# Attention scores and row maxima with one half of the TensorE array's rows for each head

## The chip, the cores and the metric

The kernel is one program on all 8 NeuronCores of one Trainium2 chip. Each core handles one batch element's every fourth query (512 of 2048 tokens), and no data pass between cores. The metric is the device time in microseconds (us) of the slowest core. Within a core, TensorE (PE in the profile; PEld are its weight loads) multiplies matrices, VectorE (DVE), ScalarE (ACT) and GpSimd (POOL) do the rest, and SyncE (SP) issues nearly all DMAs.

## The reference, cut to what matters

Four blocks follow one another on x of shape (2, 2048, 256): causal attention with 16 heads of 16 features, a mixture of 8 experts plus a shared one, a gated layer, and the same experts again.

```
qkv = sn_dense(layernorm(x), W_qkv, u_qkv, sigma_qkv)      # weights divided by a spectral norm
q, k, v = split_heads(qkv)                                 # 16 heads of 16
att = einsum('bhqd,bhkd->bhqk', q, k) * 16 ** -0.5
att = softmax(where(causal, att, -big))
x = x + sn_dense(einsum('bhqk,bhkd->bhqd', att, v), W_proj, ...)
x = x + ffn(layernorm(x)); x = x + gate(layernorm(x)); x = x + ffn(layernorm(x))
```

## The kernel before

**Three stages.** In the prologue the tokens are normalised, transposed and projected in five portions of 512 (`SEQ`: keys 0, the queries, keys 1 to 3). Then come four groups of four heads of attention, and then 40 expert units (up to the end), where TensorE multiplies nearly without a pause.

**Split numbers.** Keys and queries are kept as a high part and a low part (both in the fast 32-bit type), and a product is high*high + high*low + low*high. They are written to DRAM (`store_split`, L460 to L465, `k_s` and `q_s`) and read back in the layout that the matmuls want, with features on partitions. Two heads share one 32-row block: `kp` has, for each pair of heads, rows 0 to 31 (high), 32 to 63 (low), 64 to 95 (high again), and two constant rows, 96 and 97. The queries of one head fill only that head's 16 of each 32 rows in `qp`; the other head's 16 rows hold zeros, so that one contraction over 97 or 98 rows gives one head's scores. POOL empties the query tiles and writes row 96 (`empty_queries`, L575 to L581). There are three query tiles (`RING = 3`), so the fourth group's queries are loaded when the first group's scores are done.

**Maxima and scores.** Each score is computed twice. First `max_item` (L929 to L950) multiplies 128 queries by 512 keys into one of three PSUM banks (`ring`), DVE reduces that bank to a maximum (`take_max`; a masked form on the diagonal, L1273, a plain one elsewhere, L1276), and after 40 such banks of a group a transpose ("turn") turns the maxima into row 97 of `qp` (`transposed_max`, L735, with a DMA on ACT's queue). Then `scores` (L952 to L972) multiplies 128 keys by up to 512 queries with 98 rows, the maximum being subtracted by the last row. A step k is one block of 128 keys of one group, 16 steps a group. A step has four score matmuls: r = 0 and 1 are the two pairs of heads, s = 0 and 1 the two heads of a pair. ACT takes the exponentials (L764, L769), POOL masks the diagonal block (L630), and two steps later `values` (L974) multiplies them by the values, for which each head has its own 32 of the array's columns.

**What sets the order.** All queues are written out by hand. `STREAM` is the list of all maxima, in each group by (query block, key block, head), the head changing fastest. 49 items are done ahead of the first score (`PROLOGUE`), some between the projections (`EARLY`), eight of them each followed by a piece of the spectral norm's product (`SIG_BACK`, L920). The others are spread over the steps of the first three groups (`SLOTS`): 41 in each of groups 0 and 1, 33 in group 2, none in group 3. In a step PE has this order: scores r = 0, one maximum, scores r = 1, one maximum, values of two steps before, the other maxima. PE takes its instructions in order. A maximum waits until DVE has emptied the bank of three items before. For the longer steps (j < `JOINED` = 8 of 16) scores r wait for the exponential of the same r of the step before, for the others, of which one step's four results fill two banks together, for that of two steps before.

```
to = ps2[j % 2][:, r, s * MINW:(s + 1) * MINW] if j >= JOINED else ps2[r][:, s, c0:CH]
mm = pe.matmul(to, kp[0:ROWS, HPG // 2 * g + r, j * P:(j + 1) * P],
               qp[g % RING][0:ROWS, query_place(2 * r + s), c0:CH], start=True, stop=True)
```

Of the kernel before, what the change touches and what calls it, by code (L numbers as in the profile page):

```python
# [6 lines left out]
P = 128  # L7
# [3 lines left out]
QN = N // CPB  # L11
# [25 lines left out]
PAIR = 2 * HD  # L37
PROW = 3 * PAIR
MROW = PROW + 1
ROWS = MROW + 1  # L40
Q_PARTS = (0, 0, 1)
K_PARTS = (0, 1, 0)
# [85 lines left out]
def query_place(h):  # L128

    return h % 2 * (HPG // 2) + h // 2  # L130


def heads(s):
    return slice(s * HPG // 2, (s + 1) * HPG // 2)
# [43 lines left out]
def build(nc, xk_in, xq_in, krow_in, live_in, wqkv_in, uqkv_in, sqkv_in, wproj_in, uproj_in, sproj_in,  # L178
# [6 lines left out]
    k_s = nc.dram_tensor("k_split", [2, D, N], f32, kind="Internal").ap()  # L185
    q_s = nc.dram_tensor("q_split", [2, D, QN], f32, kind="Internal").ap()
# [3 lines left out]
    with ctx:  # L190
# [90 lines left out]
        sb("first_queries", [P, HPG, QN], f32r, sig)  # L281
# [4 lines left out]
        qp = [sb(f"qp{i}", [P, HPG, QN], f32r, quer) for i in range(RING)]  # L286
# [73 lines left out]
        s_qzero = sem("s_qzero")  # L360
# [51 lines left out]
        def _(sp):  # L412
# [22 lines left out]
            sp.dma_start(kp[PROW:ROWS, :, :].bitcast(f32), row_s[:, None, :].to_broadcast([2, NPAIR, N])).then_inc(s_krow, 16)  # L435
# [10 lines left out]
            def load_queries(g):  # L446
                sp.wait_ge(s_qzero, 2 * min(g, RING - 1) + 2)
                for s in range(2):
                    for n, part_ in enumerate(Q_PARTS):
                        src = q_s[part_, g * HPG * HD:(g + 1) * HPG * HD, :].rearrange("(r s f) t -> s f r t", s=2, f=HD)[s]  # L450
                        r0 = PAIR * n + HD * s
                        sp.dma_start(qp[g % RING][r0:r0 + HD, heads(s), :].bitcast(f32), src).then_inc(s_ql[g], 16)

            def load_keys(g, cols, done):
                rows, pairs = slice(g * HPG * HD, (g + 1) * HPG * HD), slice(g * HPG // 2, (g + 1) * HPG // 2)
                for n, part_ in enumerate(K_PARTS):
                    src = k_s[part_, rows, cols].rearrange("(r q) t -> q r t", q=PAIR)
                    sp.dma_start(kp[PAIR * n:PAIR * (n + 1), pairs, cols].bitcast(f32), src).then_inc(done, 16)

            def store_split(i):  # L460
# [3 lines left out]
                to = q_s[:, ms, :] if c == "q" else k_s[:, ms, c * CH:(c + 1) * CH]  # L464
                sp.dma_start(to.rearrange("h p t -> p h t"), kst[i % KST][:, :, :].bitcast(f32)).then_inc(s_kst[i % KST], 16)  # L465
# [42 lines left out]
            sp.wait_ge(s_m[0], 16)  # L508
# [1110 lines left out]
```

## Time and profile before

| | |
|---|---|
| time, median of 3 runs | 421.21 us (420.22 to 422.55) |
| the profiled execution's own time | 422.28 us |
| its span (the slowest core; the others 414.1 to 418.9) | 420.6 us |
| busy: PE / PEld / DVE / ACT / POOL | 386.0 / 315.4 / 274.5 / 215.5 / 148.3 us |
| mean granted TensorE clock, both dies | 0.960 and 0.961 |

The span runs from the first to the last instruction. A PE row counts the whole latency of a matmul, and neighbours overlap; how fast PE goes is seen from the distance of their starts. The two levels of TensorE's clock, 1.2 and 2.4 GHz, show as a granted clock of 0.50 and 1.00.

### The profile page before, as it was taken

Reading aid. Unit: us, or ns where it says so; the run is one execution under the profiler, and the core shown is the slowest. Engines: PE = TensorE matmul, PEld = TensorE weight load, DVE = VectorE, ACT = ScalarE, POOL = GpSimd, SP = SyncE. Lnnn points to the kernel's source line nnn. Section 1 sums busy time; section 2 is a strip of 40 time slices with the busy share of each in tenths; the row PEclk is TensorE's granted clock in tenths of the full one; section 3 lists DMA queues with packets and bytes.
Section 4 is the critical chain, followed back from the end, with each engine's and each line's share of the span. In section 5 each row is a group of like instructions: output and inputs, shape, how many; then the busy total and the mean of one; then the engine's idle time right before and its main releaser. Section 6 shows DMA issues by size and latency. Waiting matters only on the chain.

```text
span 420.6 us, 7562 instructions; the slowest of 8 cores (414.1 to 420.6 us)
## 1 busy us (share of the span) xinstructions
PE 386.0 (92%) x2838; PEld 315.4 (75%) x2838; DVE 274.5 (65%) x660; ACT 215.5 (51%) x381; POOL 148.3 (35%) x213
## 2 busy tenths in 40 slices
PE   0683999999999999999989799999999999999996
PEld 0462878755565565565669799999998999999995
DVE  2863577788879889845365885475864769554443
ACT  1674251027758758768847544535545463443331
POOL 3474034032432452451456840032242314323231
PEclk9998798559999999999989899999999999999999
DMA  7747728539902002022044000000000000000000
GB/s 180 195 113 200 190 87 219 107 109 206 208 22 95 1 2 79 1 67 86 2 125 190 2 2 2 0 2 2 0 2 2 1 2 2 2 0 26 2 0 25
DMA packets 13735, 26.87 MB, mean 64 GB/s; under 512 B 3035, under 2 KB 7476, under 8 KB 13108
## 3 DMA queue, kind: packets, MB, share of 16 engines
q1 hardware_dynamic: 13572, 26.37, 23.3%
q8 instruction: 22, 0.36, 0.4%
q14 instruction: 13, 0.11, 0.1%
q10 hardware_dynamic: 128, 0.03, 0.0%
HBM read 20.56 MB, written 5.78 MB: 63 GB/s over the span
## 4 chain that ended last, share of the span: by engine, by line
PE 72%; DVE 13%; DMA 6%; ACT 5%; issue 3%; SPq 1%; POOL 0%; DVEq 0%; ACTq 0%
PE bank L949 11%; PE ps L967 10%; PE ps L854 8%; PE ps L855 8%; PE ps L856 8%; PE bank L984 7%; PE bank L854 5%; PE bank L855 5%; PE bank L856 5%; DMA k_split<-kst 2%; ACT pr L769 2%; DMA xs<-xk_in 2%; DMA q_split<-kst 1%; DVE stats L1185 1%; DVE bank L1273 1%
## 5 line engine op out<-in xcount | busy, mean ns | idle before, releaser
L854 PE MATMUL ps<-xtf,whi 128*128 128x256 f32 x320 | 91.6, 286 | 0.3 <-DVE hf L1516 0.3
L855 PE MATMUL ps<-xtf,whi 128*128 128x256 f32 x320 | 91.0, 284 | 0.0
L856 PE MATMUL ps<-xtf,w_lo 128*128 128x256 f32 x320 | 90.9, 284 | 0.0
L663 POOL TENSOR_TENSOR hh<-hf,hh 128x512 fp32r<-128x512 f32 x30 | 39.4, 1312 | 118.3 <-ACT hh L830 118.3
L949 PE MATMUL bank<-kp,qp 97*128 97x512 f32 x160 | 69.6, 470 | 8.9 <-DMA qp<-q_split 7.2
L1276 DVE TENSOR_REDUCE part<-bank 128x1 f32<-128x512 f32 x96 | 61.9, 685 | 12.7 <-PE bank L949 12.4
L769 ACT ACTIVATE pr<-ps,exp_scale 128x1024 f32<-128x1024 f32 (+7 forms) x64 | 55.7, 924 | 17.7 <-PE ps L967 17.3
L967 PE MATMUL ps<-qp,kp 98*128 98x256 f32 (+8 forms) x256 | 63.0, 339 | 0.7 <-ACT pr L769 0.5
L854 PEld LDWEIGHTS ps<-xtf,whi 128*128 128x128 f32 x320 | 61.9, 193 | 0.8 <-DVE hf L1516 0.7
L855 PEld LDWEIGHTS ps<-xtf,whi 128*128 128x128 f32 x320 | 61.9, 194 | 0.0
L856 PEld LDWEIGHTS ps<-xtf,w_lo 128*128 128x128 f32 x320 | 61.8, 193 | 0.0
L1516 DVE SCALAR_TENSOR_TENSOR hf<-ps,b,sil 128x256 f32<-128x256 f32 x80 | 35.0, 478 | 39.2 <-PE ps L856 26.2
L830 ACT ACTIVATE hh<-hf 128x512 fp32r<-128x512 f32 x40 | 25.3, 632 | 65.9 <-DVE hf L1516 65.9
L967 PEld LDWEIGHTS ps<-qp,kp 98*128 98x128 f32 x256 | 43.7, 193 | 20.0 <-issue 8.1
L949 PEld LDWEIGHTS bank<-kp,qp 97*128 97x128 f32 x160 | 32.4, 210 | 29.8 <-DVE part L1276 10.8
L1273 DVE CUSTOM_DVE_ANT_0 bank<-bank,mask_max 128x512 f32<-128x512 f32 x64 | 43.2, 712 | 9.5 <-PE bank L949 9.1
L1435 DVE SCALAR_TENSOR_TENSOR x<-bank,gate,x 128x256 f32<-128x256 f32 x80 | 34.9, 478 | 20.9 <-PE bank L856 20.8
L572 POOL TENSOR_TENSOR w_lo<-w_raw,whi 128x256 fp32r<-128x256 f32 x60 | 44.5, 758 | 10.7 <-ACT whi L684 10.5
L630 POOL TENSOR_SCALAR_AFFINE_SELECT pr<-pr 128x128 f32<-128x128 f32 x64 | 21.0, 329 | 76.6 <-ACT pr L769 56.6
L854 PE MATMUL bank<-whi,hh 128*128 128x256 f32 x160 | 46.9, 293 | 0.4 <-DVE x L1435 0.4
L820 ACT ACTIVATE sil<-ps,b 128x256 f32<-128x256 f32 x80 | 33.3, 467 | 26.4 <-PE ps L856 26.2
L855 PE MATMUL bank<-w_lo,hh 128*128 128x256 f32 x160 | 45.5, 285 | 0.0
(201 smaller groups left out, 659.7 us busy)
## 6 DMA issues: line engine op xcount, KB each, us to landing
w_raw<-wffn_in SPq DMA_DIRECT2D x10, 768.0 KB, 5.8
kp<-k_split SPq DMA_DIRECT2D x9, 512.0 KB, 13.0
k_split<-kst SPq DMA_DIRECT2D x8, 512.0 KB, 6.1
xs<-xk_in SPq DMA_DIRECT2D x4, 512.0 KB, 8.4
kp<-k_split SPq DMA_DIRECT2D x12, 128.0 KB, 3.6
qp<-q_split SPq DMA_DIRECT2D x24, 64.0 KB, 4.3
q_split<-kst SPq DMA_DIRECT2D x2, 512.0 KB, 5.7
wq<-wqkv_in SPq DMA_DIRECT2D x3, 256.0 KB, 8.0
```

What stands on the lines that cost most here:

```text
L572: pool.tensor_tensor(piece_of(wlo, wd_lo, piece), piece_of(wraw, wd_raw, piece), piece_of(whi, wd_hi, piece).bitcast(f32), ALU.subtract).t ...
L663: pool.tensor_tensor(hh[u % HRING][1][:, :, :], hf[u % 2][:, :, :], hh[u % HRING][0][:, :, :].bitcast(f32), ALU.subtract).then_inc(s_hlo, 1)
L769: act.activation(pr[k % PRING][:, 2 * r:2 * r + 2, w0:CH], ps2[r][:, :, w0:CH], ACT.Exp, scale=exp_scale[:, 0:1]).then_inc(s_ex2, 1)
L854: pe.matmul(out_ap, lh, rh, start=start, stop=False)
L855: pe.matmul(out_ap, lh, rl, start=False, stop=False)
L856: return pe.matmul(out_ap, ll, rh, start=False, stop=stop)
L949: pe.matmul(psum[:, :], qp[g % RING][0:MROW, query_place(h), s * P:(s + 1) * P], kp[0:MROW, (HPG * g + h) // 2, c * CH:(c + 1) * CH], star ...
L967: mm = pe.matmul(to, kp[0:ROWS, HPG // 2 * g + r, j * P:(j + 1) * P], qp[g % RING][0:ROWS, query_place(2 * r + s), c0:CH], start=True, sto ...
L1273: dve.tensor_tensor_reduce(out=ring[i % RING][:, :], in0=ring[i % RING][:, :], in1=mask_max[:, :], scale=1.0, scalar=-3e38, op0=ALU.add, o ...
L1276: dve.tensor_reduce(part[g % 2][:, h, s, c:c + 1], ring[i % RING][:, :], AX.X, ALU.max).then_inc(s_mx, 1)
L1435: i = dve.scalar_tensor_tensor(xs_, py[u % 2][:, t * D:(t + 1) * D], gate[ph % 2][:, t, e:e + 1], xs_, ALU.mult, ALU.add)
L1516: i = dve.scalar_tensor_tensor(hf[u % 2][:, k, :], ps2[u % 2][:, 1, k * HALF:(k + 1) * HALF], b13[:, 1, KC * e + k:KC * e + k + 1], sil[u ...
```

## The change

`kp` and `qp` are laid out anew. The array's rows are cut in halves of 64. Head s of a pair (even and odd heads) has rows 64*s to 64*s + 49: 32 rows of products, a row of ones (or of the key mask), 16 more rows of products, a row for the maximum. A maximum then contracts 49 rows and a score 50, and the zeros are gone. Even and odd heads have different halves, and the two heads of a pair write different banks of PSUM in all steps (in the joined ones `ps2` is now indexed by s). A query tile is half as long, so each of the four groups has its own, and POOL writes ones into each whole tile once. In a step, both early maxima stand between scores r = 0 and r = 1. Keys come with four DMAs instead of three a portion, the constant rows with four instead of one; the queries still with six. The maxima's row needs two DMAs.

```diff
-PAIR = 2 * HD
-PROW = 3 * PAIR
-MROW = PROW + 1
+HROWS = 64
+PROW = 2 * HD
+LROW = PROW + 1
+MROW = LROW + HD
 ROWS = MROW + 1
+def half_rows(s, first, last):
+    return slice(HROWS * s + first, HROWS * s + last)
...
-        qp = [sb(f"qp{i}", [P, HPG, QN], f32r, quer) for i in range(RING)]
+        qp = [sb(f"qp{i}", [P, HPG // 2, QN], f32r, quer) for i in range(NG)]
...
-            sp.dma_start(kp[PROW:ROWS, :, :].bitcast(f32), row_s[:, None, :].to_broadcast([2, NPAIR, N])).then_inc(s_krow, 16)
+            for s in range(2):
+                for n, at in enumerate((PROW, MROW)):
+                    sp.dma_start(kp[half_rows(s, at, at + 1), :, :].bitcast(f32),
+                                 row_s[n:n + 1, None, :].to_broadcast([1, NPAIR, N])).then_inc(s_krow, 16)
...
             def load_keys(g, cols, done):
-                for n, part_ in enumerate(K_PARTS):
-                    src = k_s[part_, rows, cols].rearrange("(r q) t -> q r t", q=PAIR)
-                    sp.dma_start(kp[PAIR * n:PAIR * (n + 1), pairs, cols].bitcast(f32), src).then_inc(done, 16)
+                for s in range(2):
+                    both = k_s[rows, :, cols].rearrange("(r s f) n t -> s (f n) r t", s=2, f=HD)[s]
+                    hi = k_s[rows, 0, cols].rearrange("(r s f) t -> s f r t", s=2, f=HD)[s]
+                    sp.dma_start(kp[half_rows(s, 0, PROW), pairs, cols].bitcast(f32), both).then_inc(done, 16)
+                    sp.dma_start(kp[half_rows(s, LROW, MROW), pairs, cols].bitcast(f32), hi).then_inc(done, 16)
...
-                if g < RING:
-                    load_queries(g)
+                load_queries(g)
...
-                pool.memset(qp[i][:, :, :].bitcast(f32), 0.0).then_inc(s_qzero, 1)
-                pool.wait_ge(s_qzero, 2 * i + 1)
-                pool.memset(qp[i][PROW:MROW, :, :].bitcast(f32), 1.0).then_inc(s_qzero, 1)
-                pool.wait_ge(s_qzero, 2 * i + 2)
+                pool.memset(qp[g][:, :, :].bitcast(f32), 1.0).then_inc(s_qones, 1)
...
-                pe.matmul(psum[:, :], qp[g % RING][0:MROW, query_place(h), s * P:(s + 1) * P],
-                          kp[0:MROW, (HPG * g + h) // 2, c * CH:(c + 1) * CH], start=True, stop=True).then_inc(s_s1, 1)
+                rows = half_rows(h % 2, 0, MROW)
+                pe.matmul(psum[:, :], qp[g][rows, h // 2, s * P:(s + 1) * P],
+                          kp[rows, (HPG * g + h) // 2, c * CH:(c + 1) * CH], start=True, stop=True).then_inc(s_s1, 1)
...
-                    to = ps2[j % 2][:, r, s * MINW:(s + 1) * MINW] if j >= JOINED else ps2[r][:, s, c0:CH]
-                    mm = pe.matmul(to, kp[0:ROWS, HPG // 2 * g + r, j * P:(j + 1) * P],
-                                   qp[g % RING][0:ROWS, query_place(2 * r + s), c0:CH], start=True, stop=True)
+                    to = ps2[j % 2][:, s, r * MINW:(r + 1) * MINW] if j >= JOINED else ps2[r][:, s, c0:CH]
+                    rows = half_rows(s, 0, ROWS)
+                    mm = pe.matmul(to, kp[rows, HPG // 2 * g + r, j * P:(j + 1) * P], qp[g][rows, r, c0:CH], start=True, stop=True)
...
                     scores(k, 0)
-                    for i in early[:1]:
+                    for i in early:
                         max_item(i)
                     scores(k, 1)
-                    for i in early[1:]:
-                        max_item(i)
```

## Rows read from the trace of the kernel before

**Rows 1.** Stages; window, length, busy PE, PEld, DVE, ACT, POOL, PEclk, DMA share, GB/s
```profile
42.00:90.73 48.73, 46.40 (x208) 36.09 (x209) 36.02 (x86) 10.41 (x24) 12.23 (x18) 0.75 0.52 131
90.73:124.16 33.43, 33.39 (x218) 20.34 (x217) 26.83 (x60) 22.93 (x34) 11.43 (x24) 0.92 0.71 165
124.16:156.14 31.98, 31.98 (x238) 18.86 (x234) 27.66 (x64) 23.25 (x36) 13.95 (x27) 1.00 0.13 39
156.14:187.09 30.95, 30.86 (x235) 18.26 (x231) 24.75 (x53) 23.09 (x35) 14.35 (x27) 1.00 0.09 28
187.09:214.00 26.91, 26.06 (x286) 16.06 (x282) 11.48 (x18) 21.97 (x32) 8.84 (x22) 1.00 0.16 60
220.00:420.60 200.60, 193.75 (x1551) 187.55 (x1549) 121.86 (x314) 90.80 (x182) 63.12 (x62) 0.99 0.04 15
```
**Rows 2.** Timeline of one step of group 1; start us, us, engine, line [idle before]
```profile
146.45 0.16 PEld L984 LDWEIGHTS bank<-pr,vt 128*32 128x32 f32 x8 [0.25 <-issue]
146.45 0.69 PE L984 MATMUL bank<-pr,vt 128*32 128x288 f32 x8
147.07 0.30 PEld L967 LDWEIGHTS ps<-qp,kp 98*128 98x128 f32 x2 [0.47 <-issue]
147.07 0.50 PE L967 MATMUL ps<-qp,kp 98*128 98x256 f32 x2
147.41 0.40 PE L949 MATMUL bank<-kp,qp 97*128 97x512 f32 x1
147.65 0.40 PE L967 MATMUL ps<-qp,kp 98*128 98x256 f32 x2
147.89 0.39 PE L949 MATMUL bank<-kp,qp 97*128 97x512 f32 x1
148.20 0.16 PEld L984 LDWEIGHTS bank<-pr,vt 128*32 128x32 f32 x8 [0.24 <-issue]
```
**Rows 3.** PE's instructions by line, group 1; busy us, mean ns | idle before
```profile
L949 PE MATMUL bank<-kp,qp 97*128 97x512 f32 x40 | 16.3, 415 | 0.0
L967 PE MATMUL ps<-qp,kp 98*128 98x256 f32 (+8 forms) x65 | 16.3, 330 | 0.0
...
L984 PE MATMUL bank<-pr,vt 128*32 128x512 f32 x8 | 1.1, 604 | 0.0
...
L984 PE MATMUL bank<-pr,vt 128*32 128x480 f32 x8 | 1.0, 578 | 0.0
```
**Rows 4.** Groups of DVE's instructions by line, group 1
```profile
L1276 DVE TENSOR_REDUCE part<-bank 128x1 f32<-128x512 f32 x26 | 16.8, 685 | 3.4 <-PE bank L949 3.4
L1273 DVE CUSTOM_DVE_ANT_0 bank<-bank,mask_max 128x512 f32<-128x512 f32 x16 | 10.8, 713 | 1.1 <-PE bank L949 0.9
```
**Rows 5.** Waits, 187 to 215 (group 3): us in total, times, longest
```profile
ACT pr L764 <- PE ps L967: 2.9, 5, 1.3
ACT pr L769 <- PE ps L967: 2.3, 3, 1.3
```
**Rows 6.** Timeline of SP's queue in the prologue
```profile
15.31 0.31 SPq L435 DMA_DIRECT2D kp<-key_rows  x1
28.82 1.26 SPq L458 DMA_DIRECT2D kp<-k_split  x3
30.12 0.43 SPq L465 DMA_DIRECT2D q_split<-kst  x1
```
**Rows 7.** Timeline of PE in the prologue: maxima between norm products
```profile
73.36 0.48 PE L949 MATMUL bank<-kp,qp 97*128 97x512 f32 x1
73.69 0.50 PE L920 MATMUL ps<-vn,wq 128*128 128x1 f32 x4
```
**Rows 8.** Timeline: a maximum's weight load at the prologue's end
```profile
86.26 0.29 PEld L949 LDWEIGHTS bank<-kp,qp 97*128 97x128 f32 x1 [0.85 <-DVE part L1273]
```
**Rows 9.** Shorter stretches, columns as in group 1
```profile
84.00:90.00 6.00, 5.38 (x10) 2.21 (x10) 5.68 (x21) 0.27 (x1) 3.60 (x12) 0.50 0.01 3
188.00:200.00 12.00, 11.34 (x110) 6.29 (x108) 5.46 (x5) 10.85 (x12) 1.77 (x5) 1.00 0.30 117
```

More of the change, by code:

```diff
@@ L125 @@
 SLOTS = stream_slots()
[L128 to L134, printed above, removed]
+def half_rows(s, first, last):
+    return slice(HROWS * s + first, HROWS * s + last)
 def maxes_before(i):
@@ L183, in build @@
     AX = mybir.AxisListType
-    k_s = nc.dram_tensor("k_split", [2, D, N], f32, kind="Internal").ap()
-    q_s = nc.dram_tensor("q_split", [2, D, QN], f32, kind="Internal").ap()
+    k_s = nc.dram_tensor("k_split", [D, 2, N], f32, kind="Internal").ap()
+    q_s = nc.dram_tensor("q_split", [D, 2, QN], f32, kind="Internal").ap()
     row_s = nc.dram_tensor("key_rows", [2, N], f32, kind="Internal").ap()
@@ L280, in build @@
         sig = ExitStack()
-        sb("first_queries", [P, HPG, QN], f32r, sig)
+        sb("first_queries", [P, HPG // 2, QN], f32r, sig)
         ub = sb("ub", [P, 3 * D + D], f32, sig)
@@ L446, in load_queries @@
             def load_queries(g):
-                sp.wait_ge(s_qzero, 2 * min(g, RING - 1) + 2)
+                sp.wait_ge(s_qones, g + 1)
                 for s in range(2):
[L449 to L452, printed above, removed]
+                    hi, lo = (q_s[g * HPG * HD:(g + 1) * HPG * HD, n, :].rearrange("(r s f) t -> s f r t", s=2, f=HD)[s] for n in range(2))
+                    for n in range(2):
+                        sp.dma_start(qp[g][HROWS * s + n:HROWS * s + PROW:2, :, :].bitcast(f32), hi).then_inc(s_ql[g], 16)
+                    sp.dma_start(qp[g][half_rows(s, LROW, MROW), :, :].bitcast(f32), lo).then_inc(s_ql[g], 16)
             def load_keys(g, cols, done):
                 rows, pairs = slice(g * HPG * HD, (g + 1) * HPG * HD), slice(g * HPG // 2, (g + 1) * HPG // 2)
-                for n, part_ in enumerate(K_PARTS):
-                    src = k_s[part_, rows, cols].rearrange("(r q) t -> q r t", q=PAIR)
-                    sp.dma_start(kp[PAIR * n:PAIR * (n + 1), pairs, cols].bitcast(f32), src).then_inc(done, 16)
+                for s in range(2):
[3 more added lines that the diff above has]
+                    sp.dma_start(kp[half_rows(s, LROW, MROW), pairs, cols].bitcast(f32), hi).then_inc(done, 16)
             def store_split(i):
@@ L505, in sums_back @@
                                  dsum[32 * h:32 * h + 32, :]).then_inc(s_rg, 16)
-            sp.wait_ge(s_m[0], 16)
+            sp.wait_ge(s_m[0], 32)
             sp.wait_ge(s_tr, NSEQ)
@@ L608, in _ @@
             pool.wait_ge(s_sig, 1)
-            empty_queries(1)
+            for g in range(1, NG):
+                query_ones(g)
             pool.wait_ge(s_sig, 4)
             pool.tensor_tensor(rn[:, :], nrm[:, :], mhalf[:, 0:2], ALU.pow).then_inc(s_sig, 1)
-            empty_queries(2)
             pool.wait_ge(s_sig, 12)
@@ L740, in transposed_max @@
                 if g > 0:
-                    act.wait_ge(s_m[g - 1], 16)
+                    act.wait_ge(s_m[g - 1], 32)
                 act.wait_ge(s_mt, g + 1)
@@ L745, in transposed_max @@
                 act.wait_ge(s_mts, g + 1)
-                act.dma_start(qp[g % RING][MROW:ROWS, :, :].rearrange("o h (i q) -> o (h i) q", q=P).bitcast(f32),
-                              mneg_t[:, :].bitcast(f32)).then_inc(s_m[g], 16)
+                for s in range(2):
+                    act.dma_start(qp[g][half_rows(s, MROW, ROWS), :, :].rearrange("o r (i q) -> o (r i) q", q=P).bitcast(f32),
+                                  mneg_t[s * HPG // 2 * QT:(s + 1) * HPG // 2 * QT, :].bitcast(f32)).then_inc(s_m[g], 16)
             def last_high(half):
@@ L955, in scores @@
                 if j == 0 and r == 0:
-                    pe.wait_ge(s_m[g], 16)
+                    pe.wait_ge(s_m[g], 32)
                 if j >= JOINED:
@@ L1028, in _ @@
                         if taken == 0:
-                            pe.wait_ge(s_krow, 16)
+                            pe.wait_ge(s_krow, 4 * 16)
                         for i in range(taken, taken + EARLY[n][m]):
```

24 lines of the change are left out of this document (10 added, 14 removed).

## The prediction

> **What bounds the kernel now.** I read the stretches by stage first [rows 1]. The experts (220 us on) take 200.6 us with PE busy for 193.75; the change touches nothing there. The four attention groups take 33.43, 31.98, 30.95 and 26.91 us, 123.3 in all, the prologue 90.7. In groups 0 to 2 PE is busy throughout, DVE for 26.83, 27.66 and 24.75 us, ACT for some 23. In group 3, which has no maxima, ACT is the fullest beside PE (21.97 of 26.91). A PE row holds its latency, so I looked at starts in one step [rows 2]: scores at 147.07, a maximum at 147.41, scores at 147.65, a maximum at 147.89, values at 148.20. Nothing there waits for another engine: a maximum of 512 columns occupies PE for 0.24 us, a pair of 256-column scores for 0.24 too, and PE sets the pace. DVE's rows agree: of its idle time in group 1, 3.4 and 0.9 us are before maxima, ended by PE's matmul [rows 4].
>
> **What one group costs on PE.** 40 maxima [rows 3] at 0.24 are 9.6 us. The 64 scores are 32 pairs: 16 pairs of 256 columns at 0.24, and 16 pairs in the longer steps with 288 to 512 columns, 400 on average, at 0.24 x 400/256 = 0.375; together 9.8 us. The other 12.6 of 31.98 are values and what it costs to change between them and the rest.
>
> **Overlap, the part that the change is about.** No matmul of before has 64 rows, so its gain has to be bounded. Nothing overlaps: 0. Everything overlaps, each even head with the odd one behind it: half of 19.4, PE's need falls by 9.7 to 22.3 us. Between them, if weight loads still go one behind another: the pair at 147.07 has its two loads in 0.30 us where one takes 0.19, so they are 0.11 apart [rows 2]; 104 loads are 11.4 us, and PE's need is 24.0. The nearest row is the values, four heads with 32 of the array's columns each and two matmuls a head. A matmul with 32 columns less takes 26 ns less (604 and 578 ns [rows 3]), 0.83 ns a column. Eight of 288 columns would be 1.91 us one after another; the next scores start 0.62 us after the first of them, and all eight weight loads take 0.16 us [rows 2], where eight at 0.11 would take 0.77 and more. So parts of the array do work side by side in this kernel, loads too, if by columns. I take between 22.3 and 24.0, less some 1 us for those maxima that find no partner (of about 2.5 in a step, two stand together ahead of the second scores).
>
> The Trainium skill ("TensorE: Matmul & The Clock Gate", Part 3, row and column tiling) says that matmuls on different row groups run concurrently and that weight loads overlap only with matmuls of other row groups. By it the sum is the full one, 22.3 us; the trace has only the column case to show for it.
>
> **What is late next.** Either value is below DVE's 27.66 us. So the groups become bound by DVE: 41 slots a group, a reduction each 0.65 us (16.8 us for 26 plain ones) to 0.68 (10.8 for 16 masked ones) [rows 4], not touched by the change. PE won't reach that floor exactly, for its order is fixed: a maximum that waits for a bank holds the scores behind it, scores that wait for ACT hold the maxima. I let half of DVE's present idle time remain. Group 0: idle 6.6, gain 3.3. Group 1: idle 4.3, gain 2.1. Group 2: idle 6.2, gain 3.1 (31.0 to 27.9; ACT's 23.1 stays below). Group 3: ACT's idle is 4.9 us, of which 5.2 by the waits' view (a little more than the stretch) are ended by scores [rows 5]; there the two pairs of a short step go from 2 x 0.24 us to about half, 0.24 x 8 = 1.9 us, and I take 1.5. Sum: -10.0 us. Bounds: 0, and 6.6 + 4.3 + 6.2 + 4.9 = 22.0.
>
> **What it adds in the prologue.** (1) Between projections, norm products and maxima the array's division now changes. Before, PE's only such change is with the values: from a maximum to values 0.31 instead of 0.24 us, and from values to scores a load that isn't ahead, so that the first pair takes 0.34 instead of 0.24, behind a drain: the two 288-column matmuls of a head need 2 x 288 x 0.83 ns = 0.48 of the 0.62 us, so 0.14 [rows 2, 3]. Together 0.3 us there and back. Eight maxima stand alone between norm products, 0.33 us from a maximum to the product [rows 7], with DVE fully fed by about 0.7 us an item: 8 x 0.3 = 2.4 us, of which I charge 2.0. Elsewhere a change costs 0.3 us once in a batch of 3 to 6 maxima, and one to three pairs save 0.24 each; I count these as nothing, between -1 and +2 us in all. The Trainium skill ("TensorEngine Tiling (Array Packing)", Key Properties) says that changing the tiling mode drains TensorE; that is the rule which speaks against the change, and the rows from maxima to values and back agree with a drain at 0.07 and 0.14 us.
>
> (2) SP issues four key DMAs instead of three, 0.42 us each [rows 6]; the first batch (28.82 to 30.08) stands directly ahead of the store of the queries, which starts the chain to the first maximum at 42 us: +0.4. Three more for the constant rows at 15.31, some 0.4 each, push everything behind them in the queue; SP then comes to the store at 21.19 at about 21.6: +0.4. The later batches are behind waits for stores. Bytes and their sizes stay (the constant rows double to 256 KB). Together +0.8, from 0 to 2. (3) POOL's six memsets of 1.8 us become four half as long; POOL is behind nothing critical, 0. The fourth queries come earlier, 0. The maximum's second DMA, 0.4 us on ACT's queue once a group, has eight maxima ahead of its use as cover: 0; bare, 1.6 us. Experts' weights follow the groups' ends and come earlier: 0.
>
> **Sum.** -10.0 + 2.0 + 0.8 = -7.2 us. The profiled execution took 422.28 (span 420.6 and 1.7 around it), so its like would take 415.1. The median of the runs is 1.07 lower, 421.21: the forecast is 414.0.
>
> **Rivals.** *A, the clock.* At 84 to 90 us the maxima wait for DVE, the longest wait 0.85 us before a load [rows 8], and the granted clock is 0.50, the lower level [rows 9]. A PE that in groups 0 to 2 waits for DVE could lose its clock there. Then its streams double: values (512 + 480 + ... + 32 = 4352 columns, twice, at 0.83 ns: 7.2 us) 14.5, overlapped scores and maxima 9.7 to 19.4, the rest (12.6 - 7.2) 5.4: 39 us a group against 30, or 0.3 us lost for each us. From 24 of the forecast 88 us of groups 0 to 2 at the low level, 7.2 us of gain are gone and it is slower. With half of them low: 414 + 13 = 427. Against it: in group 3 PE waits for ACT again and again, and from 188 to 200 the clock stays at 1.00 [rows 9]. The Trainium skill (the clock-gate page, Part 1) has idle as the reason for the lower level; the stretch at 84 us agrees, that of group 3 sets a limit to it. Chance 0.12.
>
> *B, no overlap.* The halves go one after the other as before. Then only the prologue's 2.8 us remain: 424.0. For it: nothing with 64 rows is in the trace. Against: the values' loads. Chance 0.11.
>
> *C, the new order eats it.* With DVE full, the second early maximum waits a reduction, 0.65 us, ahead of scores r = 1, and ACT's second exponential with it: eight long steps in each of groups 0 to 2, of which half lies beside ACT's idle time: 2.6 x 3 = +7.8 us, 421.8. Against: ACT has 8.7 us of idle time in group 1 (31.98 - 23.25). Chance 0.11.
>
> **How the numbers follow.** The forecast has 0.66, and its own range is 405 to 419 (three quarters of the idle time gone, or a third). A measurement tells a change from none at about 0.5%, 2.1 us: faster is below 419.1, slower above 423.3. Faster: 0.64 of the forecast's case and 0.04 of C, 0.68. Same: 0.12, mostly C. Slower: A, most of B, 0.20. The range from 405 to 424 leaves A and the tails out.
>
> **What would show it.** Starts of the two scores of a pair a few hundredths of a us apart, and of two early maxima too; the distance from scores r = 0 to r = 1, at 256 columns, goes from 0.58 with one maximum between to about 0.45 with two. Stretches of 30.1, 29.9, 27.9 and 25.4 us for the groups, with DVE over 90% busy and PE's weight loads ended by DVE's reductions. Maxima and norm products at 72 to 79 us some 0.3 us further apart, the first maximum at 42.8. Experts as before at 200.6. The forecast is wrong if groups 0 to 2 show a clock of 0.50 (A), if pairs start 0.11 us or more apart with ends 0.21 apart for 512 columns (B), or if ACT waits for scores longer than now while DVE idles too (C).

## The result and the profile after

The change makes the kernel slower: 471.5 us (median of 5 runs, 469.33 to 472.31) against 421.65 us (5 runs of the kernel before beside them, 420.22 to 422.55), a ratio of 1.116 with a 95% interval of 1.110 to 1.122. The forecast was 414.0, at most 424.

This is the page of the slowest core, core 7: the span, then the granted clock and the DMA share in tenths over 40 slices, then groups of instructions (count | busy us, mean ns | idle before, releaser).

```profile
span 469.8 us, 7571 instructions; the slowest of 8 cores (436.0 to 469.8 us)
...
PEclk9987895555555555555559798999999999999999
DMA  7776559409990200020210510000000000000000
...
L945 PE MATMUL bank<-kp,qp 49*128 49x512 f32 x160 | 76.6, 678 | 7.9 <-issue 5.0
...
L964 PE MATMUL ps<-qp,kp 50*128 50x256 f32 (+8 forms) x256 | 79.8, 519 | 2.6 <-ACT pr L759 1.4
...
L1270 DVE TENSOR_REDUCE part<-bank 128x1 f32<-128x512 f32 x96 | 61.7, 685 | 35.8 <-PE bank L945 35.8
```

A maximum now takes 678 ns where it took 415 [rows 3]. The clock row says why: from 70 us on it reads 5 for 15 slices, 176 us. Before, on the slowest core, the fall in the same place lasted some two slices (the same row of its page):

```profile
PEclk9998798559999999999989899999999999999999
```

The columns below are those of [rows 1]: window and length, busy us of PE, PE's loads, DVE, ACT and POOL, granted clock, DMA share, GB/s. Core 7's stages: prologue from 42 us, groups 0 to 3, experts.

```profile
42.00:104.44 62.44, 55.70 (x207) 39.20 (x208) 38.43 (x89) 13.83 (x30) 7.77 (x17) 0.66 0.56 114
104.44:148.30 43.86, 42.35 (x217) 19.07 (x218) 26.36 (x59) 22.81 (x34) 11.30 (x24) 0.50 0.78 134
148.30:191.27 42.97, 42.89 (x238) 18.96 (x235) 27.68 (x63) 23.53 (x36) 13.85 (x27) 0.50 0.06 20
191.27:233.39 42.12, 42.04 (x237) 19.19 (x233) 25.13 (x53) 23.32 (x35) 14.34 (x27) 0.50 0.09 26
233.39:261.35 27.96, 26.39 (x274) 13.79 (x274) 11.06 (x16) 21.58 (x31) 8.02 (x20) 0.77 0.12 49
267.00:469.80 202.80, 195.55 (x1556) 188.75 (x1555) 122.93 (x317) 90.88 (x182) 63.93 (x64) 0.98 0.04 14
```

Against [rows 1] the first scores come 13.7 us later (104.44 instead of 90.73), groups 0 to 2 take 10.4, 11.0 and 11.2 us more, group 3 1.1, what follows 1.9: together 49.2, which is the difference of the spans (469.8 and 420.6). The work of DVE in group 1 is the same, 27.68 us instead of 27.66, and it isn't what fills the stage. PE is busy for 42.89 of 42.97 us, at 0.50, the lower of its two levels (1.2 GHz).

The cores don't agree with each other. Core 4 (467.9 us) was at 0.50 in all three groups as well; core 5 had the highest mean clock (0.902) and was the fastest. Its groups 0 and 1, same columns:

```profile
99.92:140.36 40.44, 31.18 (x217) 14.48 (x217) 25.98 (x59) 22.79 (x34) 11.33 (x24) 0.75 0.81 146
140.36:172.07 31.71, 30.19 (x238) 13.64 (x234) 27.05 (x63) 23.30 (x36) 13.03 (x26) 0.85 0.08 27
```

Its group 0 shows a second loss beside the clock: PE stood idle for 8.9 us of the 40.44. Timeline of PE at its end, and the waits between 125 and 137 us:

```profile
135.16 0.80 PE L964 MATMUL ps<-qp,kp 50*128 50x256 f32 x3 [8.90 <-ACT pr L759]
ACT whi L678 <- DMA w_raw<-wffn_in: 10.1, 1, 10.1
```

ACT splits the experts' weights between its exponentials, in order. It waited 10.1 us for a load of them (`w_raw`) that SP had issued at 114.5 us, 14 us after the one ahead of it, with 8 loads of keys and 12 of queries between. Before, on the same core, 6.5 us and 6 loads of each lay between, and PE had no gap over 0.3 us in groups 0 to 2 on any core. In the kernel after core 1 lost 9.7 us in this way, core 0 2.2 and core 7 1.4.

Core 5 is also the place to see what the change was made for. Timeline of PE in one step of its group 1 at the upper level (start us, us, engine, line):

```profile
160.17 0.19 PEld L964 LDWEIGHTS ps<-qp,kp 50*128 50x128 f32 x2 [0.57 <-issue]
160.17 0.39 PE L964 MATMUL ps<-qp,kp 50*128 50x256 f32 x2
160.39 0.40 PE L945 MATMUL bank<-kp,qp 49*128 49x512 f32 x2
160.63 0.28 PE L964 MATMUL ps<-qp,kp 50*128 50x256 f32 x2
160.85 0.75 PE L980 MATMUL bank<-pr,vt 128*32 128x320 f32 x8
```

Two maxima (x2) hold PE for 0.24 us, 160.39 to 160.63, where one did [rows 2]. The whole stretch from the first scores to the values takes 0.68 us, where it took 1.13 [rows 2]. So in such a step overlap is full, and rival B is out. At the lower level, on core 7:

```profile
179.30 0.58 PE L964 MATMUL ps<-qp,kp 50*128 50x256 f32 x2
179.68 0.63 PE L945 MATMUL bank<-kp,qp 49*128 49x512 f32 x2
180.11 0.41 PE L964 MATMUL ps<-qp,kp 50*128 50x256 f32 x2
180.45 1.08 PE L980 MATMUL bank<-pr,vt 128*32 128x256 f32 x8
```

Here the two maxima take 0.43 us, and a pair of scores 0.34 to 0.38, more than the 0.24 that it took without overlap at the upper level [rows 2]. So the question for the experiments was what took the clock. The prediction had one answer (rival A: PE waits for DVE); the rows above, with PE at 100%, speak against it. The other is that matmuls which use 49 or 50 rows of the array don't bring the upper level back, however busy PE is.

### The profile page after: what moved, and what is told of

Read it like the earlier page. It is cut to its first block, busy times and chain, and to the rows that moved or that the text cites. A ratio compares the mean times of both kernels' runs of the same rounds, so it can differ in the third digit from the quotient of the medians.

```text
span 469.8 us, 7571 instructions; the slowest of 8 cores (436.0 to 469.8 us)
## 1 busy us (share of the span) xinstructions
PE 429.8 (91%) x2838; PEld 318.7 (68%) x2838; DVE 273.1 (58%) x660; ACT 216.5 (46%) x381; POOL 140.4 (30%) x211
## 4 chain that ended last, share of the span: by engine, by line
PE 67%; DVE 10%; DMA 9%; SPq 5%; issue 4%; ACT 4%; ACTq 0%; POOL 0%; DVEq 0%; POOLq 0%
PE bank L945 9%; PE ps L849 8%; PE bank L980 8%; PE ps L850 7%; PE ps L851 7%; PE ps L964 6%; PE bank L849 5%; DMA w_raw<-wffn_in 5%; PE bank L851 4%; PE bank L850 4%; DMA key_rows<-krow_in 2%; DMA live<-live_in 2%; PE ps L915 2%; ACT pr L764 1%; PE bank L1125 1%
## 5 line engine op out<-in xcount | busy, mean ns | idle before, releaser
L945 PE MATMUL bank<-kp,qp 49*128 49x512 f32 x160 | 76.6, 678 | 7.9 <-issue 5.0
L964 PE MATMUL ps<-qp,kp 50*128 50x256 f32 (+8 forms) x256 | 79.8, 519 | 2.6 <-ACT pr L759 1.4
L764 ACT ACTIVATE pr<-ps,exp_scale 128x1024 f32<-128x1024 f32 (+7 forms) x64 | 56.4, 925 | 37.7 <-PE ps L964 37.3
L945 PEld LDWEIGHTS bank<-kp,qp 49*128 49x128 f32 x160 | 36.5, 296 | 46.3 <-DVE part L1270 18.0
L964 PEld LDWEIGHTS ps<-qp,kp 50*128 50x128 f32 x256 | 44.2, 288 | 27.0 <-issue 13.4
L980 PE MATMUL bank<-pr,vt 128*32 128x512 f32 (+15 forms) x384 | 54.4, 660 | 0.0
L1429 DVE SCALAR_TENSOR_TENSOR x<-bank,gate,x 128x256 f32<-128x256 f32 x80 | 34.9, 478 | 20.9 <-PE bank L851 20.8
## 6 DMA issues: line engine op xcount, KB each, us to landing
qp<-q_split SPq DMA_DIRECT2D x24, 64.0 KB, 10.4
```

Source lines behind the costliest of these rows:

```text
L764: act.activation(pr[k % PRING][:, 2 * r:2 * r + 2, w0:CH], ps2[r][:, :, w0:CH], ACT.Exp, scale=exp_scale[:, 0:1]).then_inc(s_ex2, 1)
L945: pe.matmul(psum[:, :], qp[g][rows, h // 2, s * P:(s + 1) * P], kp[rows, (HPG * g + h) // 2, c * CH:(c + 1) * CH], start=True, stop=True). ...
L964: mm = pe.matmul(to, kp[rows, HPG // 2 * g + r, j * P:(j + 1) * P], qp[g][rows, r, c0:CH], start=True, stop=True)
L980: mm = pe.matmul(po[rows, w0:CH], lhs, pr[k % PRING][:, h, w0:CH], start=(j == 0), stop=(j == KT - 1))
```

## Experiments on the clock

Lengths and clocks of groups are given as "group 0/1/2/3" and come from stage windows like those above. Since cores of one execution differ in clock, the core is named each time.

**1. Fewer rows, no overlap.** The kernel before, with every score and maximum on rows 0 to 49 (48 for maxima). Nothing overlaps, the order is the old one and the waits are the old ones.

```diff
-  pe.matmul(psum[:, :], qp[g % RING][0:MROW, ...], kp[0:MROW, ...])
+  pe.matmul(psum[:, :], qp[g % RING][0:49, ...], kp[0:49, ...])
-  mm = pe.matmul(to, kp[0:ROWS, ...], qp[g % RING][0:ROWS, ...])
+  mm = pe.matmul(to, kp[0:50, ...], qp[g % RING][0:50, ...])
```

> The kernel before, with one edit: the maxima contract rows 0 to 48 and the scores rows 0 to 49 of the same tiles, for all heads (the low parts, the mask row and the subtracted maximum are left out of the products). All these matmuls then use the lower half of the array's rows, one behind another; no two can overlap, columns, order, DMAs are as before. Theory 1 (half-row matmuls by themselves don't keep the clock up, however busy PE is): granted clock 0.50 through the groups, PE's streams of a group go from 27 to 53 us, time 490 to 530 us. Theory 2 (the clock falls because overlap leaves PE with less streaming and more waiting): clock as before, 420 to 425 us. Theory 3 (the layout's DMAs and the new order do it): as before, 420 to 425 us.

Measured: 520.27 us, ratio 1.236 (1.230 to 1.242). Stages of core 2, groups 0 to 3, columns as above:

```profile
99.73:154.97 55.24, 55.24 (x219) 31.49 (x217) 29.21 (x60) 23.73 (x34) 11.64 (x25) 0.50 0.43 100
154.97:211.60 56.63, 56.63 (x237) 31.75 (x234) 29.66 (x63) 24.29 (x35) 13.96 (x28) 0.50 0.08 22
211.60:266.40 54.80, 54.80 (x235) 30.83 (x232) 26.54 (x52) 23.88 (x34) 13.27 (x27) 0.50 0.06 20
266.40:310.57 44.17, 44.02 (x274) 26.21 (x274) 11.48 (x19) 22.18 (x31) 9.05 (x22) 0.50 0.08 31
```

This is the main row of the case. PE is busy for 56.63 of 56.63 us, waits for nobody, runs the instruction stream of before, and is granted 0.50. Waiting for DVE can't be what keeps the clock down here. The Trainium skill ("TensorE: Matmul & The Clock Gate", Part 1) has idle as what brings the lower level. This row differs from that: PE has no idle time in it and stays at 0.50, and the measurement decides.

It also splits the change in two. Fewer rows cost 99 us (421 to 520); overlap, together with the new order and the other DMAs, gives back 49 of them (520 to 471.5). In group 1 overlap is worth 56.63 - 42.97 = 13.7 us at the lower clock. Its greatest value was 9.7 us at the upper level, so at most 19.4 at half the clock.

**2. Which rows count: the size of the tile or their number?** 64 rows is the largest size that fits half of the array, 66 does not. Same edit as above, with 64, 66 and later 82 in place of 49 and 50.

> The kernel before with maxima and scores contracting rows 0 to 63 (the rest of each product is left out): the whole of one half of the array. With 50 rows the clock was 0.50 in all groups. Theory 1a (a matmul in a 64-row tile doesn't keep the clock up): 0.50 in the groups, 515 to 525 us. Theory 1b (the number of rows in use counts, and 64 are more than 50): stretches above 0.50, under 500 us.

> The same with rows 0 to 65, two more, which takes the matmuls out of the half. Theory 1a: clock 1.00 in the groups as in the kernel before, 419 to 424 us. Theory 1b: hardly other than with 64 rows.

> The kernel before with maxima and scores contracting rows 0 to 81. With 66 rows the clock was 0.50 in groups 0 to 2 and 0.58 to 0.63 in group 3, with 97 and 98 rows 1.00. If the number of rows in use is what counts: somewhere between, with stretches of 1.00 in the groups, 425 to 500 us. If 66 rows were low for another reason (contents of the rows): still 0.50, about 505 us.

Measured: 64 rows 520.83 us (1.236), the same as 50. 66 rows 505.18 us (1.198, 1.187 to 1.210), still 0.50 in groups 0 to 2. Core 5 with 66 rows, groups 1 and 3:

```profile
140.23:196.85 56.62, 56.62 (x237) 31.92 (x233) 29.65 (x63) 24.29 (x35) 13.93 (x28) 0.50 0.07 22
...
251.16:290.85 39.69, 39.41 (x274) 23.86 (x274) 11.46 (x18) 22.07 (x31) 8.18 (x20) 0.58 0.09 38
```

Group 1 is that of 50 rows to 0.01 us; group 3, which has no maxima and more values, gets a little of its clock back. So the half-array tile isn't the cause: 66 rows don't fit in it and are as slow. With 82 rows (median 451.97) one execution holds both levels. The granted clock of its core 0, then of its core 1, over the 40 slices:

```profile
PEclk9997899559999999999999899999999999999999
...
PEclk9996997555555599999899989999999999999999
```

Core 0 had groups of 35.35/31.98/30.95/26.64 us at 0.86/1.00/1.00/1.00, which is the kernel before but for group 0; core 1 had 55.22/37.01/30.89/28.17 at 0.50/0.84/1.00/0.94.

The kernel before loses the upper level too, in the prologue, on every core. What differs is when it comes back. Start and end of that stretch at 0.50, in us, over the eight cores of each profiled execution:

| rows in scores and maxima | falls at | back at |
|---|---|---|
| 98 and 97 (before) | 68 to 76 | 89 to 96 |
| 82 | 70 to 75 | 94 to 108 on six cores, 151 and 155 on two |
| 66 | 70 to 78 | 278 to 286, in group 3 |
| 64 | 66 to 77 | 298 to 319 |
| 50 and 49 | 64 to 74 | 309 to 319, behind the scores |
| 50 and 49, overlapped (after) | 68 to 79 | 109, 110, 113, 136, 150, 176, 242, 246 |

The first five rows have the same instruction stream. How many rows its matmuls use decides when the clock comes back; overlap helps some cores, and leaves two down past the end of group 2.

**3. The new layout with all rows.** The kernel after, with every matmul over both halves (rows 0 to 112 or 113), so that no two overlap; rows 50 to 63 of the keys are filled by one more DMA.

```diff
+  sp.dma_start(kp[ROWS:HROWS, :, :].bitcast(f32), row_s[1:2, None, :]...)
-  rows = half_rows(h % 2, 0, MROW)
+  rows = slice(0, HROWS + MROW)
-  rows = half_rows(s, 0, ROWS)
+  rows = slice(0, HROWS + ROWS)
```

> The changed kernel, with both kinds of matmul contracting rows 0 to 112 or 113 at once instead of a head's own half (each product is then the sum over both heads of a pair, and rows 50 to 63 of the keys are filled with ones by one more DMA). Layout, DMAs, memsets and order stay as changed. Theories 1 and 2: no half rows and no overlap, so the clock is back at 1.00 in the groups, and the time is that of before plus what the prologue's DMAs cost, 421 to 430 us. Theory 3 (layout, DMAs, order): 450 us or more.

Measured: 452.31 us (448.02 and 456.61). Its groups on core 5 take 34.89/32.63/31.74/26.66 us at 0.96/1.00/1.00/1.00, 125.9 together against 123.3 of before [rows 1]. Core 5 is the best of the eight. On the others group 0 takes 38.0 to 42.8 us at 0.83 to 0.89: PE waits there 2.5 to 7.5 us for ACT, and ACT for `w_raw`, as above, and on those seven cores the clock falls once more, for 3.4 to 10.2 us, and comes back. Most of the 26 us of the profiled execution (448.02) lie ahead of the groups: the filling DMA puts the first maximum at 50 to 55 us, where it was at 37 to 43. So the other parts of the change (layout, order, DMAs) cost time and bring a gap with a short fall, but they don't keep the clock down.

Zeros don't decide it either. A score of before has 98 rows, of which the queries fill 50, and the clock is up; a score of after has 50 rows, all filled, and the clock is down. What goes with the clock in all of these kernels is the number of rows that the matmul uses. The rows of zeros of before weren't as idle as they looked.

**4. Only scores or only maxima with half of the rows.** As 3, with one of its two edits.

> The changed kernel, with the score matmuls over both halves at once (rows 0 to 113, a sum of two heads, keys' rows 50 to 63 filled with ones by one more DMA), the maxima still in halves. The filling DMA delays the prologue, as in the run with all matmuls full, where the first maximum started at 50 to 55 us instead of 42 to 45. Theory 1 (what keeps the clock up is the share of matmuls over more than 64 rows): the clock in groups 0 to 2 lies between that of the changed kernel (0.5 to 0.85) and 1.00, and is 1.00 in group 3, which has no maxima; attention (first score to last) 125 to 140 us instead of 130 to 157. Theory 2 (time in which PE streams): the same direction, with less overlap. If half-row maxima alone are enough to lose the clock: 0.50 in groups 0 to 2, over 140 us.

> The changed kernel, with the maxima over both halves at once (rows 0 to 112, with the same filling DMA), the scores still in halves. Theory 1: groups 0 to 2 near 1.00 for the most part; group 3, with half-row scores and 32-column values alone, keeps 1.00 if it starts there (as some cores of the changed kernel did) or falls to 0.50. Attention 120 to 135 us. If half-row scores alone are enough: 0.50 in all groups, over 140 us.

Measured: 516.94 us (1.226, 1.216 to 1.236) and 514.41 us. But those are the times of one or two cores. In the first, core 4 took 60.79/61.46/54.63/26.62 us at 0.50/0.50/0.55/1.00, while core 0 took 41.09/36.3/34.53/26.62 at 0.84/1.00/1.00/1.00; the other cores' spans were near 450. In the second, granted clock of core 0 (511.7 us), then of core 1:

```profile
PEclk9966897555555555555555699999999999999999
...
PEclk9995799755999999999998999999999999999999
```

In the next run of the same kernel cores 1 and 5 were the slow ones, so it isn't a property of a core. Half of the work with few rows is enough to keep some core at the lower level for three groups. At the upper level these kernels have a cost of their own: group 1 takes 36.3 and 34.9 us at 1.00, where it takes 32.6 with all rows in both (experiment 3). There matmuls over a half and over the whole array alternate within a step. Both kernels also carry the late first maximum of experiment 3. This didn't say whether scores or maxima matter more: the result is a mixture in either case, and neither beats the whole change.

**5. Is it PE's waiting after all?** Two kernels ask rival A directly. In the first, the kernel after, DVE's reductions read 256 of 512 columns (part of the maxima is left out), so that PE waits less.

```diff
-  dve.tensor_reduce(part[...], ring[i % RING][:, :], AX.X, ALU.max)
+  dve.tensor_reduce(part[...], ring[i % RING][:, 0:CH // 2], AX.X, ALU.max)
```

> The changed kernel, with DVE reducing 256 of each maximum's 512 columns (the other half is left out), so that PE hardly waits for DVE in the groups; matmuls are all there. If PE's waits for DVE are what takes the clock down in half-row work: clock up for most of the groups, 420 to 440 us. If busy half-row work is itself too little: 0.5 to 0.85 as in the changed kernel, 455 to 475 us.

Measured: 463.76 us (448.84 to 468.82, 4 runs). Core 5 held the upper level in groups 2 and 3 (38.13/29.74/27.05/24.23 us at 0.72/0.84/1.00/1.00), core 3 did not (37.32/42.44/41.6/27.96 at 0.77/0.50/0.50/0.78). Fewer waits for DVE may help a little, but they don't bring the clock back on all cores. The test isn't clean: six of the cores wait 6.4 to 11.0 us in group 0 for ACT and `w_raw`, core 3 for 8.0, and the low stretch of core 3 begins in that gap (129.9 us) and lasts 105.8 us.

In the second, PE does more: each of the value matmuls of groups 0 to 2, which use 128 rows, runs twice.

```diff
-  mm = pe.matmul(po[rows, w0:CH], lhs, pr[k % PRING][:, h, w0:CH], ...)
+  for again in range(2):
+      mm = pe.matmul(po[rows, w0:CH], lhs, pr[k % PRING][:, h, w0:CH], ...)
```

> The changed kernel, with each value matmul of groups 0 to 2 issued twice into the same sums (outputs and softmax sums double alike). It adds 7.2 us of streams in 32-column tiles a group at the upper clock, 14.5 at the lower. If such tiles count for the clock as full matmuls do, PE is busy with them for over a third of a group and the clock returns: 0.9 to 1.0 in the groups, 425 to 450 us in all. If they do not: 0.50 as before and 3 x 14 us more than the changed kernel, 500 to 515 us.

Measured: 458.29 us (455.47 and 461.12), below every run of the kernel after (469.17 at the least), with 7.2 us more of work at the upper clock in each of three groups. I had expected 425 to 450. Groups 1 and 2 of core 1:

```profile
135.33:171.12 35.79, 35.16 (x367) 17.07 (x363) 27.39 (x63) 23.09 (x36) 13.23 (x26) 0.95 0.08 24
171.12:204.96 33.84, 33.04 (x365) 16.98 (x361) 24.95 (x53) 22.87 (x35) 14.83 (x29) 1.00 0.10 29
```

367 matmul records instead of 238, and 35.79 us where core 7 of the kernel after took 42.97 at 0.50. The slowest core, 7, had 48.98/38.04/33.84/24.18 at 0.78/0.85/1.00/1.00: it too comes back (10.2 us of its group 0 are PE's wait for ACT and `w_raw`). From the fall in the prologue all eight cores are back at 102 to 114 us. Core 7 of the kernel after was busy for 42.89 of 42.97 us and didn't come back, so what helps here can't be a busier PE; it is the share of matmuls with 128 rows. These runs and those of the kernel after were made at different times; the per-core clocks are what I rest on.

**6. The other side: a lighter PE with all rows.** The kernel before with maxima of groups 1 to 3 over 256 columns (half of the keys' maxima is left out); all 97 rows stay. PE then has to wait for DVE now and then, with full rows.

```diff
-  pe.matmul(psum[:, :], ..., kp[0:MROW, ..., c * CH:(c + 1) * CH])
+  w = CH if g == 0 else CH // 2
+  pe.matmul(psum[:, 0:w], ..., kp[0:MROW, ..., c * CH:c * CH + w])
```

> The kernel before, with the maxima of groups 1 to 3 over 256 instead of 512 columns (DVE still reduces 512, the rest stale). PE's need in groups 0 and 1 falls by 40 x 0.12 = 4.8 us, as overlap of the maxima would make it, but all matmuls keep their 97 or 98 rows. Theory 1 (half rows cost the clock): clock 1.00 in the groups, groups 0 and 1 bound by DVE at 28 to 30 us, 411 to 417 us in all. Theory 2 (a PE that waits for DVE loses its clock): stretches of 0.50 in the groups, over 421 us.

Measured: 420.31 us (417.58 to 423.01), ratio 0.999 (0.994 to 1.004), where I had expected 411 to 417. In the profiled execution (423.01) cores 2 and 3 were granted 0.81 in groups 1 and 2 and set the time; the others took 407.4 to 414.8. Groups 0 and 1 of core 0 (407.6 us):

```profile
86.76:117.22 30.46, 30.46 (x218) 19.22 (x217) 26.67 (x60) 22.88 (x34) 11.34 (x24) 0.85 0.78 181
117.22:145.68 28.46, 28.23 (x237) 17.27 (x233) 27.04 (x63) 23.18 (x36) 13.58 (x26) 1.00 0.14 44
```

Group 1 takes 28.46 us with DVE busy for 27.04, 95%, and the clock at 1.00. That is close to the stage the forecast had in mind (29.9 us for it), though PE's own need is here some 27.2 us (an estimate, 31.98 less the 4.8 of the shorter maxima), as much as DVE's.

Cores 4 and 7 did otherwise, and rival A isn't out altogether. Core 4 just ahead of and in its group 1, columns as above:

```profile
104.00:112.00 8.00, 6.75 (x66) 4.42 (x62) 5.96 (x19) 4.94 (x9) 3.46 (x8) 1.00 0.62 146
112.00:129.00 17.00, 17.00 (x89) 11.41 (x88) 11.09 (x20) 7.93 (x12) 2.82 (x8) 0.50 0.11 29
129.00:150.00 21.00, 21.00 (x184) 12.73 (x184) 19.36 (x49) 16.82 (x28) 11.84 (x22) 1.00 0.09 36
```

With all rows PE was idle for 1.25 us of 8 (it waited for ACT, and ACT 2.5 us for `w_raw`), the clock fell for 17 us and came back; group 1 took 32.65 us there, and 32.17 on core 7. In the kernel before no core fell in group 1. So a PE that waits can lose its clock with full rows too. The difference is in the return.

## Experiments on the order and the prologue

**7. The old order of the early maxima** (rival C), in the kernel after:

```diff
   scores(k, 0)
-  for i in early:
+  for i in early[:1]:
       max_item(i)
   scores(k, 1)
+  for i in early[1:]:
+      max_item(i)
```

> The changed kernel, with the order of a step put back: one early maximum after scores r = 0, one after scores r = 1. Theory 1: clock near 0.50 as in the changed kernel, 465 to 480 us (fewer maxima stand side by side, so slower by up to 10). Theory 2: PE has less overlap and streams longer, so the clock is up for more of the time: 430 to 455 us. Theory 3 with the order as its cause: below 450 us.

**8. The last norm products in one batch,** so that the array's division changes less often there:

```diff
-  if i in SIG_BACK:
-      back_product(SIG_BACK[i])
+  if i == BACK_DONE:
+      for m in range(NBACK):
+          back_product(m)
```

> The changed kernel, with the eight norm products after one maximum instead of one after each of eight. The array's division then changes twice there instead of 16 times. If changes between 64-row and 128-row matmuls are what lengthened the prologue (attention starts at 104.4 us in the slowest core, 90.5 before): the start of attention comes 6 to 8 us earlier, and the time is 462 to 467 us. If it is the lower clock alone: within 2 us of the changed kernel.

**9. Both.**

> The changed kernel with both edits that each brought it down by 8 to 11 us: the old order of a step, and the norm products in one batch. If the two gains are of separate places (groups, prologue), they add: 450 to 455 us. If both are only other draws of where the clock recovers: 455 to 465 us. In no case below 421, since matmuls are still of 49 and 50 rows.

Measured: 463.09 us (463.06, 463.11), 460.38 us (ratio 1.094, 1.085 to 1.102) and 458.98 us (452.74, 465.21). Each is 8 to 13 us better than the kernel after, and they don't add. The group lengths say where it lies. With the old order core 2 has 41.89/41.97/37.98/24.23 us at 0.50/0.50/0.64/1.00, and core 6 41.9/30.26/30.26/27.97 at 0.50/0.86/0.93/0.77. A group at the lower level takes 42 us in either order, and what is gained is that some cores come back earlier. I can't say that the order does this, and not the shift in time that comes with it. Of the batch one thing is plain: from the first maximum to the first scores it takes 55.9 to 57.7 us, against 58.0 to 59.5 on six cores of the kernel after (53 on two, whose clock fell later, at 79 us). By the medians that is 2 us, which is what I had charged for those switches. The rest of the 10 us is in where the clock stood.

## Where the prologue's 14 us come from

The first scores of before come at 83.2 to 90.5 us on its cores, those of after at 98.3 to 105.9. Two parts can be told apart.

First maximum: 41.9 to 47.7 us instead of 37.3 to 43.1, 3 us between the slowest cores (45.0 and 42.0) and 5 between the medians. SP's queue of core 7 in the prologue, and the waits of core 7 between 20 and 50 us (waiting tile and line <- releaser: us in total, times, longest):

```profile
15.68 2.71 SPq L434 DMA_DIRECT2D kp<-key_rows  x4
...
21.37 0.42 SPq L442 DMA_DIRECT2D live<-live_in  x1
```

```profile
POOL vt L592 <- DMA live<-live_in: 10.0, 1, 10.0
...
ACT vt L685 <- POOL vt L592: 7.0, 1, 7.0
...
PE ps L849 <- ACT vt L685: 5.9, 1, 5.9
```

The four DMAs for the constant key rows hold SP for 2.71 us, 0.68 each; before, one took 0.31 [rows 6]. Behind them stands a small load, `live`, now issued at 21.37 us and 18.59 before, and from it a chain goes through POOL's and ACT's parts of the values to a projection on PE, which waited for 5.9 us. Before, POOL waited 2.7 us for the same load. I had counted what is queued on SP, but only as far as the store of the queries.

From there to the first scores: 53.1 to 59.5 us instead of 45.9 to 48.5; between the slowest cores 59.4 and 48.5, 11. PE in the prologue of core 7, maxima between norm products:

```profile
80.15 0.79 PE L945 MATMUL bank<-kp,qp 49*128 49x512 f32 x1
80.88 1.01 PE L915 MATMUL ps<-vn,wq 128*128 128x1 f32 x4
81.82 0.79 PE L945 MATMUL bank<-kp,qp 49*128 49x512 f32 x1
```

A round takes 1.67 us here. Before, product to product was about 0.7, DVE's pace [rows 7]. The maximum's 512 columns at 0.83 ns are 0.43 us of it, which is the clock; the rest is four small products of 128 rows and two changes of the array's division. Experiment 1, which has before's DMAs and no change of order, needs 53.5 to 59 us for the same stretch (first maximum at 37.8 to 42.2, first scores at 91 to 101). So most of this part too comes with the rows and not with the DMAs; the 2 us of experiment 8 are the switches' share.

## Why the prediction was wrong, point by point

**What bounds the kernel now: right.** PE by its starts, 0.24 us for a maximum and for a pair of scores. Experiment 6 confirms it: columns taken from the maxima with nothing else changed shorten group 1 from 31.98 to 28.46 us.

**Overlap: right within a step, and at its upper end there.** Both maxima of a pair take 0.24 us at the upper level, both weight loads of a pair 0.19 where one took that (core 5 at 160.17), and a step's scores and two maxima 0.68 instead of 1.13, of 0.48 us to be won. (The working had 0.83 ns a column from two rows that are 26 ns and 32 columns apart, which is 0.81; nothing hangs on it.) The Trainium skill ("TensorE: Matmul & The Clock Gate", Part 3) has it so, and the trace agrees. Group 3, at a clock of 1.00, went from 26.9 to 24.2 us (core 1 of the kernel with values twice, experiment 5, whose group 3 is that of the kernel after); I had 25.4.

**What is late next: the step that failed.** I asked which engine comes next and answered DVE, with every duration of PE taken at the level of before. What is late next is PE itself at 1.2 GHz. The sum had no term for the clock at all. The forecast for groups 0 to 2, 30.1/29.9/27.9 us, measured 43.86/42.97/42.12 on the slowest core. Only the fastest core came near it in places (31.71 us at 0.85 in group 1), and even its span was 436.0. Nor is it shown that DVE would have been the bound at the upper level. With its reductions halved (experiment 5, core 5), DVE is busy for 15.56 us of group 2, the clock is at 1.00, and the group still takes 27.05, where the forecast had 27.9 with DVE as the bound: waits between PE and ACT hold it there too. The 28.46 us of experiment 6 fit the floor that I had for DVE, but PE needed as much.

**The experts' weights: a term that I put at nothing.** "Experts' weights follow the groups' ends and come earlier: 0". One load of them comes later, behind 20 loads of keys and queries where there were 12, and ACT waits for it in front of PE's scores: 8.9 and 9.7 us of group 0 on the two cores with the highest clock, none before. A forecast of 30.1 us for group 0 would have missed there at any clock.

**Rival A: the right place, half of the cause, half of the price.** I gave it 0.12. It let PE lose the clock where it waits, so I set it against group 3 of before, where PE waits and the clock stays. That comparison was with full rows and said nothing of 50. Experiment 1 takes waiting away as what keeps the clock down: busy for 100% and low for four groups. Experiments 3 and 6 leave it as one thing that can let the clock fall: with all rows it fell behind a gap on seven cores and on two, for 3.4 to 17 us. Its price was 39 us a group, with 5.4 us for changes and loads left at their old size; at 43 us those and the pairs' loads slow down too (a pair of scores 0.34 to 0.38 us). And I had half of three groups low, where on the slowest core it was all of them.

A count that was at hand ahead of the change: the columns of scores and maxima are three fifths of PE's work in a group by the starts (19.4 of 31.98 us), and all of that goes from 97 rows to 49. I looked at the granted clock only for idle time, never for what the instructions at 1.00 had in common.

**The prologue: one term too small, one missing.** +2.8 us forecast, some 14 measured. SP's share was the sum of issues on the way to one store (0.8); the four issues cost 2.71 us and the late load behind them was on another path, some 3 us. The switches cost the 2 us that I charged (experiment 8), and the lower clock under the norm products and maxima, which I hadn't in the sum, are the rest, some 9 (11 less 2, an estimate).

**Rival C** had no room to show itself: where PE runs at 0.50, ACT isn't near the bound (23.53 of 42.97 us busy). Experiment 7 puts the same 42 us on a group with the old order. At the upper level it stays untested.

**Experts:** 202.8 us instead of 200.6, in a window cut a little wider; their clock is 0.98. Nothing of the change is there.

**What stays open.** How the chip weighs rows and idle time when it grants the clock. Core 0 of the kernel after, around the end of its group 0, columns as in the stages:

```profile
112.00:124.00 12.00, 11.98 (x103) 4.90 (x100) 11.47 (x26) 10.42 (x17) 5.87 (x12) 0.96 1.05 187
124.00:132.00 8.00, 5.75 (x59) 2.84 (x57) 4.36 (x16) 3.12 (x7) 2.18 (x6) 0.87 0.37 104
132.00:188.00 56.00, 55.84 (x308) 25.17 (x304) 37.70 (x81) 31.40 (x45) 16.29 (x34) 0.50 0.08 26
```

It was at 0.96 for 12 us with the new matmuls, had 2.25 us of idle time within 8 us, and then ran 56 us at 0.50 with no pause. So overlapped halves can hold the upper level for a while. I read these rows as a gap that lets the clock fall and few rows that keep it from coming back. It fits the other kernels: behind a gap in or near group 0 the clock was low for 3.4 to 17 us with all rows (experiments 3 and 6), and for 20.5, 20.5 and 61.4 us on cores 1, 5 and 0 of the kernel after. But no experiment set a gap by itself, and core 6 of the kernel after fell at 146.2 us, for 47.8 us, with PE idle for only 0.57 of the 8 us ahead. Why one core recovers and its neighbour doesn't is open as well. No version with half of the rows came below the kernel before.

## What to carry to other kernels

In this kernel matmuls with fewer of the array's rows cost the clock of everything around them, so a change that splits rows, or trims padding from them, is to be priced at 1.2 GHz too, not only at the clock of the profile ahead of it. The cheap test is the old kernel with fewer rows and no overlap: if its granted clock falls with PE busy throughout, the saving has to be worth more than the doubling. Loads queued behind an added DMA, small ones and those for a later stage, are to be followed one by one to their last reader, not only those on the path that is known.

## What the runs showed of the hardware that was not expected

- The same instruction stream with 98, 82, 66, 64 and 50 rows in scores and maxima took 421, 452, 505, 521 and 520 us; its group 1 took 31.98 us at the upper and 56.6 at the lower level.
- Between those ends cores of one execution stand at one or the other level for tens of microseconds (82 rows: group 0 in 35.35 us on core 0, 55.22 on core 1).
- More work of 128 rows made a kernel faster: 458.29 us with values twice, 471.5 without, in runs made at different times.
- Two matmuls on the two halves of the rows cost PE what one does, weight loads included: 0.24 us for two maxima at 2.4 GHz, 0.43 at 1.2.
- A gap of 1.25 us of PE within 8 us was followed by 17 us at 0.50 with PE busy throughout and with 97 and 98 rows (core 4 of experiment 6), and then by the upper level.
- One load of weights that landed late stopped ACT for 10.1 us and PE for 8.9, whose next scores wait for the exponential behind it in ACT's order (core 5 of the kernel after).
